# The first 1x1 layer on half-precision parts instead of full-precision operands

### What is the reference?

```python
# v: (16, 256, 56, 56) float32
def layer0(x, w1, bn_*, w2, b2):                   # x is group-normalised here
    t = einsum('bchw,oc->bohw', x, w1)             # the first 1x1 layer: 256 -> 64 channels
    t = relu(t * scale + (bn_beta - bn_mean * scale))
    weight = einsum('bchw,oc->bohw', t, w2) + b2   # 64 -> 9 taps * 16 groups
    out = (weight * patches_3x3(x)).sum(over the 9 taps)
x = x + layer0(_gn(x), ...)
x = x + conv3x3(_gn(x), mean|w| * sign(w))         # layer 1
```

### Which lines change?

The normalised block is written twice by ACT, once in full precision (XN, still read by DVE) and once in half precision (the high part of XS). POOL subtracts the two for the low part, in its stream behind the second add of a block. W1 is scaled and split into two half-precision parts at the start by DVE, which also makes the low parts of the first two blocks. The hidden layer is then six half-precision matmuls: low and high weights by the high part, high weights by the low part, for both tiles. To make room, two buffers that take unread results (JUNK) are single instead of double, so ACT waits for its own last write before the next, and SEL is smaller.

```diff
+        XS = sb("XS", [P, 2, KT, WIDE], F16)
-        W1 = sb("W1", [P, KT, 2 * MID])
+        W1 = sb("W1", [P, 2, KT, 2 * MID], F16)
-        JUNK = [sb("JUNK_X", [P, 2, KT * PIX // PIECES], F16), sb("JUNK_X1", [P, 2, KT * BLK], F16)]
+        JUNK = [sb("JUNK_X", [P, KT * PIX // PIECES], F16), sb("JUNK_X1", [P, KT * BLK], F16)]
...
+        def normalised_low(eng, n, b):
+            eng.wait_ge(xh_ready, n * NB + b + 1)
+            eng.tensor_tensor(XS[:, 1, :, :], XN[:, :, inner(b)], XS[:, 0, :, :], ALU.subtract).then_inc(xl_ready, 1)
...
         # POOL, in a block's adds
                         pool.tensor_tensor(acc, PROD[:, 0, :, :] if i == 1 else acc, PROD[:, k, :, :], ALU.add
                                            ).then_inc(added, 2 if i == 1 else 1)
+                        if k == 2 and norm_block(im, j):
+                            normalised_low(pool, norm_block(im, j)[0], norm_block(im, j)[2])
...
         # ACT, sums for the statistics
-                    if later(before + h - 1):
-                        act.wait_ge(sums_ready[kind], before + h - 1)
+                    if later(before + h):
+                        act.wait_ge(sums_ready[kind], before + h)
...
+            def normalise_high(n, parity, b):
+                if later(n * NB + b):
+                    act.wait_ge(hidden_done, n * NB + b)
+                act.activation(pixels(XS[:, 0, :, :]), rows4(X[:, parity, :, cols_of(b)]), ACT.Identity,
+                               bias=NORM_UP[:, 0, parity, 1:2], scale=NORM_UP[:, 0, parity, 0:1]).then_inc(xh_ready, 1)
...
                     if norm_block(im, j):
                         normalise(*norm_block(im, j))
+                        normalise_high(*norm_block(im, j))
                     if nxt:
                         high(g, 0, buf)
...
         # DVE, at the start
+            setup(dve.tensor_scalar(W1F, W1F, W1SCALE, None, ALU.mult), 2)
+            setup(dve.tensor_copy(W1[:, 0, :, :], W1F), 3)
+            setup(dve.tensor_tensor(W1[:, 1, :, :], W1F, W1[:, 0, :, :], ALU.subtract))
...
         # PE
+            HIDDEN_PASSES = [(h, t, hx) for h, hx in ((0, 0), (1, 0), (0, 1)) for t in range(KT)]
...
-                for t in range(KT):
-                    ins = pe.matmul(PS[:, HID, 0:WIDE], W1[:, t, :], XN[:, t, inner(b)], start=t == 0, stop=t == KT - 1)
+                for i, (h, t, hx) in enumerate(HIDDEN_PASSES):
+                    if (hx, t) == (1, 0):
+                        pe.wait_ge(xl_ready, g + 1)
+                    ins = pe.matmul(PS[:, HID, 0:WIDE], W1[:, h, t, :], XS[:, hx, t, :],
+                                    start=i == 0, stop=i == len(HIDDEN_PASSES) - 1)
```

More of the change, by code:

```diff
@@ L52 @@
 XCONV = 256.0
+W1SCALE = 64.0
 SUMS = TAPS - 1
@@ L111, in program @@
         CW = sb("CW", [P, KT, TAPS, KT * P], F16)
-        W1 = sb("W1", [P, KT, 2 * MID])
+        XS = sb("XS", [P, 2, KT, WIDE], F16)
+        W1 = sb("W1", [P, 2, KT, 2 * MID], F16)
         W2 = sb("W2", [P, 2, TAPS * WROWS], F16)
         B2 = sb("B2", [TPT * WROWS, 3, WT])
-        SEL = sb("SEL", [TPT * WROWS, TPT, P], F16)
+        SEL = sb("SEL", [TPT * WROWS, P], F16)
         GAVG = sb("GAVG", [P, P])
@@ L161, in program @@
         xn_ready = sem("xn_ready")
+        xh_ready = sem("xh_ready")
+        xl_ready = sem("xl_ready")
         hidden_done = sem("hidden_done")
@@ L179, in program @@
         CONSTS = 9
-        BN_SETUP, SETUP = 8, 15
+        W1_SETUP, BN_SETUP, SETUP = 4, 11, 18
         spare = X1[:, 1, :, :].rearrange("p t s -> p (t s)")
@@ L190, in program @@
         LAST = spare[:, KT * TAPS * KT * P + P:KT * TAPS * KT * P + P + KT * WIDE].rearrange("p (t s) -> p t s", t=KT)
-        W2D = spare[:, KT * TAPS * KT * P + P + KT * WIDE:][:, 0:TAPS * WROWS]
-        W2F = spare[:, KT * TAPS * KT * P + P + KT * WIDE + TAPS * WROWS:][:, 0:TAPS * WROWS]
+        staging = PROD[:, TAPS - 2, :, :].rearrange("p t s -> p (t s)")
+        W1F = staging[:, 0:KT * 2 * MID].rearrange("p (t m) -> p t m", t=KT)
+        W2D = staging[:, KT * 2 * MID:][:, 0:TAPS * WROWS]
+        W2F = staging[:, KT * 2 * MID + TAPS * WROWS:][:, 0:TAPS * WROWS]
         TENSOR_TAPS = (0, 2, 4, 6)
@@ L278, in _ @@
                 sp.dma_start(X[:, 0, t, part], x_dram[0, :, t, part]).then_inc(first_loaded[i], 16)
-            for dst, src in ((GAVG[:, :], group_avg), (W1[:, :, :], w1t), (BN[:, :], bn), (W2F[:, :], w2t),
-                             (B2[:, 0, :], b2_rows), (SEL[:, :, :], tap_sel), (HSC[:, :], half_scale), (MASK[:, :], low_mask),
+            for dst, src in ((GAVG[:, :], group_avg), (W1F, w1t), (BN[:, :], bn), (W2F[:, :], w2t),
+                             (B2[:, 0, :], b2_rows), (SEL[:, :], tap_sel), (HSC[:, :], half_scale), (MASK[:, :], low_mask),
                              (IDENT, identity)):
@@ L297, in step @@
                     if j == NB - 2 and im.after2:
-                        sp.wait_ge(xn_ready, (im.n + 1) * NB)
+                        sp.wait_ge(xh_ready, (im.n + 1) * NB)
                         load_image(image(x_dram, im.n + 2), im.parity)
@@ L307, in _, with sum_block_early @@
         def _(pool):
+            pool.memset(XS[:, :, :, :].rearrange("p h t s -> p (h t s)").bitcast(F32), 0.0).then_inc(border_ready, 1)
             pool.memset(XN[:, :, :], 0.0).then_inc(border_ready, 1)
             pool.memset(HL[:, :, :, :].rearrange("p h t s -> p (h t s)").bitcast(F32), 0.0).then_inc(border_ready, 1)
-            def sum_block_early(g, acc):
+            def sum_block_early(g, acc, ahead):
                 terms = [PROD[:, k, :, :] for k in POOL_TAPS]
@@ L321, in sum_block_early @@
                     pool.tensor_tensor(acc, acc, terms[i], ALU.add).then_inc(added, 1)
+                    if i == 2:
+                        normalised_low(pool, ahead[0], ahead[2])
                 pool.wait_ge(added, g * SUMS + len(terms))
@@ L348, in step @@
                             sum_abs(j - 1)
-                        sum_block_early(g, acc)
+                        sum_block_early(g, acc, norm_block(im, j))
                         continue
@@ L370, in piece_sums @@
                 for h, func in enumerate((ACT.Identity, ACT.Square)):
-                    junk = JUNK[kind][:, h, :].rearrange("p (a b) -> p a b", a=2)
+                    junk = JUNK[kind][:, :].rearrange("p (a b) -> p a b", a=2)
                     junk = rows4(junk) if kind else junk
-                    if later(before + h - 1):
-                        act.wait_ge(sums_ready[kind], before + h - 1)
+                    if later(before + h):
+                        act.wait_ge(sums_ready[kind], before + h)
                     act.activation(junk, src, func, accum_out=PART[:, kind, h, piece:piece + 1]
@@ L392, in x_piece_sum @@
                 size = KT * PIX // PIECES
-                if piece >= 2:
-                    act.wait_ge(sums_ready[0], 2 * (piece - 1))
-                act.activation(JUNK[0][:, piece % 2, :], X[:, 0, t, quarter * size:(quarter + 1) * size], ACT.Identity,
+                if piece >= 1:
+                    act.wait_ge(sums_ready[0], 2 * piece)
+                act.activation(JUNK[0][:, :], X[:, 0, t, quarter * size:(quarter + 1) * size], ACT.Identity,
                                accum_out=PART[:, 0, 0, piece:piece + 1]).then_inc(sums_ready[0], 2)
@@ L471, in _ @@
             root(0, 0)
-            act.wait_ge(border_ready, 1)
+            act.wait_ge(border_ready, 2)
             normalise(0, 0, 0)
+            normalise_high(0, 0, 0)
             normalise(0, 0, 1)
@@ L476, in _ @@
             hidden(0, 0)
+            normalise_high(0, 0, 1)
             act.wait_ge(consts_ready, SETUP)
-            act.wait_ge(border_ready, 2)
+            act.wait_ge(border_ready, 3)
             for i in range(WT - 1):
@@ L666, in _ @@
             scale_and_bias(0, 0, 0)
+            setup(dve.tensor_scalar(W1F, W1F, W1SCALE, None, ALU.mult), 2)
+            setup(dve.tensor_copy(W1[:, 0, :, :], W1F), 3)
+            setup(dve.tensor_tensor(W1[:, 1, :, :], W1F, W1[:, 0, :, :], ALU.subtract))
             dve.wait_ge(bn_sqrt, 1)
-            setup(dve.reciprocal(BNF[:, 2:3], BNF[:, 1:2]), 2)
-            setup(dve.tensor_tensor(BNF[:, 3:4], BN[:, 0:1], BNF[:, 2:3], ALU.mult), 3)
-            setup(dve.tensor_tensor(BNF[:, 4:5], BN[:, 2:3], BNF[:, 3:4], ALU.mult), 4)
@@ L671, in _ @@
-            setup(dve.tensor_tensor(BNF[:, 5:6], BN[:, 1:2], BNF[:, 4:5], ALU.subtract), 5)
-            setup(dve.tensor_scalar(BNF[:, 8:9], BNF[:, 3:4], 1.0 / XSCALE, None, ALU.mult))
-            setup(dve.tensor_scalar(BNF[:, 6:7], BNF[:, 3:4], LOSCALE / XSCALE, None, ALU.mult))
+            setup(dve.reciprocal(BNF[:, 2:3], BNF[:, 1:2]), 5)
+            setup(dve.tensor_tensor(BNF[:, 3:4], BN[:, 0:1], BNF[:, 2:3], ALU.mult), 6)
+            setup(dve.tensor_tensor(BNF[:, 4:5], BN[:, 2:3], BNF[:, 3:4], ALU.mult), 7)
@@ L675, in _ @@
```

(29 more changed lines are left out.)

### Where does the old version spend its time?

The page is one execution under the profiler, slowest core; times in us unless marked ns, Lnnn a source line. Parts: engine busy times, 40 slices in busy tenths (PEclk is TensorE's granted clock), DMA queues, the critical chain, the costliest instruction groups (busy, mean ns, idle before and its releaser), DMA issues.

```text
span 2160.9 us, 32009 instructions
## 1 busy us (share of the span) xinstructions
PE 2090.1 (97%) x10404; PEld 992.1 (46%) x10404; DVE 1793.7 (83%) x1986; ACT 1221.6 (57%) x1999; POOL 1627.6 (75%) x770
## 2 busy tenths in 40 slices
PE   4779999999999999999999999999999999999999
PEld 2334444444444444444444444444444444444454
DVE  6988888888888888888888888888888888888611
ACT  5657565664756566564656656565665646544320
POOL 4767888788888878888887888888888888888500
PEclk9989999999999999999999999999999999999999
DMA  4100202011020200202020020202002020000000
GB/s 172 60 1 18 86 27 86 27 46 69 26 86 26 86 28 27 80 33 84 22 86 25 27 88 27 86 26 86 28 26 86 26 86 26 27 26 26 35 35 35
DMA packets 36905, 108.06 MB, mean 50 GB/s; under 512 B 2944, under 2 KB 32224, under 8 KB 32736
## 3 DMA queue, kind: packets, MB, share of 16 engines
q1 hardware_dynamic: 36704, 105.62, 12.7%
HBM read 54.23 MB, written 51.38 MB: 49 GB/s over the span
## 4 chain that ended last, share of the span: by engine, by line
PE 82%; DVE 8%; issue 5%; ACT 4%; DMA 0%; SPq 0%; POOL 0%; DVEq 0%; ACTq 0%; POOLq 0%
PE PS L806 65%; PE PS L763 6%; PE PS L773 5%; PE PS L788 4%; ACT JUNK_X L375 2%; DVE WZ L624 1%; PE PS L831 1%; DVE HL L632 1%; DVE PROD L592 1%; DVE PROD L590 1%; ACT PS L442 1%; DVE PROD L597 1%; ACT WH L431 1%; DVE PROD L594 0%; DVE X L639 0%
## 5 line engine op out<-in xcount | busy, mean ns | idle before, releaser
L806 PE MATMUL PS<-HL,CW 128*128 128x456 f16 x8064 | 1659.4, 356 | 5.6 <-DVE HL L632 4.6
L361 POOL TENSOR_TENSOR X<-X,PROD 128x912 f32<-128x912 f32 x618 | 1310.6, 2121 | 119.9 <-DVE PROD L592 50.0
L806 PEld LDWEIGHTS PS<-HL,CW 128*128 128x128 f16 x8064 | 763.4, 97 | 805.5 <-issue 97.3
L431 ACT ACTIVATE WH<-PS,B,MASK 96x456 f16<-96x456 f32 x336 | 243.8, 725 | 335.1 <-PE PS L773 328.3
L375 ACT ACTIVATE JUNK_X<-X 128x784 f16<-128x784 f32 (+1 forms) x464 | 410.9, 888 | 9.9 <-POOL X L361 9.9
L361 POOL TENSOR_TENSOR X<-PROD 128x912 f32<-128x912 f32 x103 | 219.0, 2127 | 214.5 <-DVE PROD L590 214.5
L590 DVE TENSOR_TENSOR PROD<-PS,XN 128x2736 f32<-128x2736 f32 x112 | 336.4, 3004 | 49.2 <-PE PS L788 45.9
L597 DVE TENSOR_TENSOR PROD<-PS,XN 128x1824 f32<-128x1824 f32 x112 | 230.3, 2057 | 86.2 <-PE PS L788 64.0
L420 ACT ACTIVATE T<-PS,BNF 128x456 f16<-128x456 f32 x112 | 81.9, 731 | 362.0 <-PE PS L763 362.0
L592 DVE TENSOR_TENSOR PROD<-PS,XN 128x1824 f32<-128x1824 f32 x112 | 230.0, 2054 | 45.4 <-PE PS L788 31.1
L624 DVE SCALAR_TENSOR_TENSOR WZ<-PS,B,WH 96x456 f16<-96x456 f32 x336 | 228.5, 680 | 22.3 <-ACT WH L431 21.7
(11 more groups left out here) (64 smaller groups left out, 832.4 us busy)
## 6 DMA issues: line engine op xcount, KB each, us to landing
out_dram<-X SPq DMA_DIRECT2D x112, 448.0 KB, 2.9
X<-x_dram SPq DMA_DIRECT2D x30, 1568.0 KB, 9.8
X<-x_dram SPq DMA_DIRECT2D x4, 784.0 KB, 6.6
X<-conv_w_dram SPq DMA_DIRECT2D x1, 2304.0 KB, 11.5
X<-w2t_dram SPq DMA_DIRECT2D x1, 144.0 KB, 7.3
W<-w1t_dram SPq DMA_DIRECT2D x1, 128.0 KB, 7.8
SEL<-sel_dram SPq DMA_DIRECT2D x1, 72.0 KB, 6.7
GAVG<-group_avg_dram SPq DMA_DIRECT2D x1, 64.0 KB, 8.2
```

What stands on the lines that cost most here:

```text
L361: pool.tensor_tensor(acc, PROD[:, 0, :, :] if i == 1 else acc, PROD[:, k, :, :], ALU.add).then_inc(added, 2 if i == 1 else 1)
L431: act.activation(WH[:, buf, :], PS[0:TPT * WROWS, WTILE, 0:WIDE], ACT.Identity, bias=B2[:, 2, i:i + 1], scale=MASK[:, :]).then_inc(high_re ...
L806: ins = pe.matmul(PS[:, CONV + o, 0:WIDE], CW[:, t, k, P * o:P * (o + 1)], HL[:, h, t, tap_of(b, k)], start=first, stop=last)
```

### How long did it take before?

| what | value |
|---|---|
| time, median of 3 runs | 2162.62 us (2162.25 to 2162.69) |
| the profiled execution's own time, its span | 2162.84 us, 2160.9 us |
| PE busy | 2090.1 us, 97% |
| DVE busy | 1793.7 us, 83% |
| POOL busy | 1627.6 us, 75% |
| ACT busy | 1221.6 us, 57% |
| PE, first 1x1 layer (L763) | 204.1 us |
| PE, 3x3 convolution (L806) | 1659.4 us |

### What did the forecast say?

The prediction took POOL to replace PE as the limit at about the old pace: about +5 us for blocks, 6 us for images, 2 to 3 us for the start, giving 2175 us, between 2135 and 2198; slower 0.55.

### Faster or slower?

New time over old: 0.9971, so close to no change.

The kernel with the change takes 2157.24 us, median of 8 runs (2154.73 to 2158.39), beside 2162.65 us for the kernel before (8 runs): a ratio of 0.9971, with an interval of 0.9960 to 0.9982. It is 5.4 us faster. The range on record holds the number, but the forecast was that the kernel becomes slower.

What follows compares the result with a forecast made beforehand.

Steps and rivals of the forecast that it cites:

- PE's saving, 0.48 us a block, about 50 us in all: Hidden layer on PE: six half-precision matmuls take 1.32 us against 1.80, saving 0.48 us a block, about 50 us over 105 blocks.
- So POOL replaces PE as the limit: POOL, with the subtraction as eighth operation, needs about 18.3 us a block; the 50 us are not collected, about +5 us.
- 0.16 us of waiting before each of the eight operations: POOL's adds each stand behind 0.16 to 0.19 us of semaphore time; eight operations were priced at 2.28 us each.
- the duration of an add for the subtraction: With no row for a half-precision-output subtraction on POOL, its 128x912 shape was taken to cost an add's 2.12 us.
- The pace that the prediction compared with: The kernel before was taken to need 127.58 us for seven blocks, 18.23 us each.
- ACT's second normalisation, 0.4 us an image: It takes 1.12 us on ACT, for which DVE waits in the long step; with POOL's lag, 6 us in all.
- The start, 2 to 3 us: Ahead of the first hidden layer, one more ACT pass and one more subtraction lengthen the start by 2 to 3 us.

### Why was the prediction wrong about the sign?

In this part an interval is the time from the start of one block's hidden layer (the first 1x1 layer) to that of the next; an image has seven. A step is the stretch of an engine's stream that belongs to one block. The sums are those that ACT makes for the statistics of the normalisations, and the JUNK buffers take the part of their output that nobody reads.

**What happened.** The time moved by two nearly equal amounts. Six half-precision matmuls instead of four full-precision passes made the kernel about 28 us faster: with the change and two JUNK buffers taken in turn, it took 2134.83 us beside 2163.14 us. The single JUNK buffers, to which the change went to make room, gave 22 us of it back: alone, in the kernel before, they took it from 2163.4 to 2185.72 us. The measured 5.4 us are their difference to within a microsecond, and the main cause of how little was gained is the single buffers.

**PE's saving, 0.48 us a block, about 50 us in all.** The size of one was right: the intervals that PE paces went from 17.89 to 17.43 us and from 18.05 to 17.58 us. The count was too high. Two intervals of each image's seven stay at 18.46 and 18.53 us with either hidden layer, as long as there are two JUNK buffers; in the second of them ACT's sums end last, in the first probably DVE's own work (below). The first two images do not gain either. What is left is 2.33 us an image (126.87 - 124.54).

**"So POOL replaces PE as the limit", at 18.3 us a block.** The prediction held that POOL, with the subtraction as its eighth operation in a block, needs about as long as a block took before, so that PE's saving is not collected. This is the step that failed, and it alone turned the sign: without it the prediction's sum comes to some 40 us below the kernel before. Without any subtraction the kernel took 2156.17 us, practically the 2157.24 us of the change: POOL set no pace. Two terms of its sum were mis-sized. The prediction put 0.16 us of waiting before each of the eight operations. In the trace that gap stands before two of them; the others start within 0.08 us of the end of the one before, around the subtraction even some 0.05 us ahead of it. In the list of groups, where the prediction read the gaps, 50.0 of the 119.9 us are waits for DVE's products and no cost of an add. And it took the duration of an add for the subtraction, which takes 1.86 us. One block's eight operations, from 937.69 to 954.88 us in the trace, take 17.19 us and not 18.3. The Trainium skill says in its page Perfetto Trace Analysis, section GPSIMD Engine Instruction, to time such instructions by the spacing of their starts and not by the reported duration. The trace agrees in that the two differ: the starts are 1.82 to 2.28 us apart, and the durations alone (seven of 2.12 us and one of 1.86) would give 16.7 us for the block's 17.19. How near POOL was to the limit the doubled subtraction shows: with nine operations, 19.11 us, POOL set the pace and the time was 2258.58 us. The pace that the prediction compared with was also a little high: its 127.58 us are one of the longest images, and every second one takes 126.87 us.

**ACT's second normalisation, 0.4 us an image.** It costs nothing from the third image on: the intervals are the same without it, the longest 19.38 us with single and 18.54 us with two JUNK buffers. In the step read from the trace ACT makes it while it would wait for PE. That ACT is what DVE waits for in the long step was rightly seen, and moving one sum out of that step took the next interval from 18.53 to 17.55 us; the prediction only hung the wrong operation on it.

**What the prediction left out.** The diff shows the JUNK buffers going from double to single and the wait that grows with it, and the prediction's sum has no term for it. A sum that waits for the end of the one just before it starts 0.13 to 0.14 us later than one that does not (1.06 us from start to start instead of 0.93, 0.97 instead of 0.83). The trace shows what is waited for: each sum is an ACTIVATE and a read of the accumulator of 0.19 us behind it, and it is the read that raises the semaphore. Without the wait the next ACTIVATE starts 0.10 us before the read ends, with it 0.03 us after. That looks small beside any row of the page. But the sums stand in a row of four or six, and in three steps of each image everything behind them, the split of the convolution's input and the weight rows, is what DVE and then PE wait for: 1.42 us an image. The Trainium skill, Perfetto Trace Analysis, section DVE / Act Engine Instruction, gives the order in which an instruction ends: the next one may begin its prefetch when the last one has finished executing, and the last one's semaphore update follows only when its writes have been acknowledged. The trace agrees in the overlap of 0.10 us that the wait takes away; no run here separates the parts of the 0.13 us.

**The start, 2 to 3 us.** The first hidden layer began 1.06 us later and took 2.44 us instead of 3.38, so the first row of products begins at 29.38 us where it began at 29.26. The loss came later, in the first two images: 8.8 us, for which the prediction had no term. In the profiled executions two buffers instead of the single ones take 4.9 us of it away, leaving out the second normalisation and the subtraction as well 2.4 us more, and 1.5 us stay. TensorE's granted clock lies within these amounts, not beside them: from 72 to 100 us it was 0.76 with the change, 1.00 before, and 0.88 in the kernel before with nothing but the single buffers. Ten matmuls put, in each block of the first image, where PE waits for DVE's first row of products took 4.9 us off the change (2152.34 us) and 3.3 us off the kernel before, so some 2 us are the change's own. What brought the clock down is open: with four matmuls a block added instead, PE's wait was shorter than in the kernel before (1.55 to 1.65 us against 1.85), and the clock fell all the same, to 0.78 and 0.87.

**What stays argued and not shown.** That DVE's own work sets the interval of 18.46 us is read from PE's wait of 0.23 us for DVE's last term and was not tested. How the 8.8 us of the first two images divide is read from one profiled execution of each kernel.

### What carries over to other kernels?

- A buffer nobody reads still orders the engine that writes it. When a change goes from two buffers to one, price the wait per instruction by the spacing of starts, and count how many stand in a row ahead of something another engine waits for.
- Make room by sharing before making it single: two buffers for both kinds of sums, taken in turn, hold little more than one for each (1792 elements a partition against 1680), and were worth 22 us here; with one sum moved the kernel took 2122.14 us, and 2117.08 us with PE kept at work in the first image.
- For an engine that might become the limit, add up start-to-start spacings of a stretch in which it works without a break; durations and gaps from a list of groups gave 18.3 us for what took 17.2.

### What did the runs show of the hardware?

- On POOL a subtraction of 128x912 with one half-precision operand and a half-precision result took 1.86 us, the full-precision add 2.12 us.
- TensorE's granted clock falls in the first image in different places in kernels that differ little (0.76 from 72 us with the change; 0.76 from 86 us with two JUNK buffers; 1.00 through both windows with the sum moved). Ten matmuls a block put into PE's wait there took 3 to 5 us off three kernels; four a block, which left a wait of 1.55 to 1.65 us, took off nothing in the median.
- A sum on ACT with an accumulator output appears as an ACTIVATE and an ACTIVATION_READ_ACCUMULATOR of 0.19 us, and the second raises the semaphore. The next sum starts 0.10 us before that read ends when it does not wait for it, and 0.03 us after when it does.
